# SyncE fetches two of the 128 gathered rows of each tile, token by token, and the second choice of rows moves four turns ahead

## The chip, the cores and the metric

The kernel runs on one core of a Trainium2 chip. The metric is device time in microseconds (us): the median of several runs of the whole program. The core has five instruction streams: TensorE (PE, with its weight loads as PEld), VectorE (DVE), ScalarE (ACT), GpSimd (POOL) and SyncE (SP). SyncE computes nothing; it issues DMAs. "SPq" and "POOLq" in the rows are the instruction queues of SyncE and GpSimd.

## The reference

The input x is 128 graphs of 64 nodes with 128 features. Four residual blocks follow each other, each on a layer-normed input: graph attention, a memory attention, graph messages, a feed-forward layer on the 31 nodes of a graph with the largest router weight. Only the second block is touched:

```
q      = (x @ Wq) for 8 heads
scores, indices = two top-16 of 128 keys per head, all pairs, top 16 of those; softmax
k, v   = sum over the 16 chosen rows of score * keys_table[row], score * values_table[row]
out    = causal attention of q, k, v within the graph, then @ Wo
```

Each token needs 8 heads x 16 rows of the table; a row is a key and a value together, 256 floats (1 KB). There are 131,072 rows.

## The kernel before

8,192 tokens are worked through in 64 tiles of 128 tokens (one token per partition), two tiles per pass of a hardware loop. A tile has 24 turns: 8 heads with three groups of rows each (`ROW_GROUPS`: 5, 6 and 5 rows). In each turn TensorE multiplies the landed rows of one group with diagonal matrices that hold the weights, and sums them in PSUM (`weigh`). Around this, the same turns carry the dense work of the previous tile (attention out, messages, feed-forward) and of the next tile (norms, graph attention, queries, and the choice of its rows). The turn of each of these is written out by hand in constants (`T_SIMS`, `T_KEYS`, `T_PAIRS`, ...). The choice is made for four heads at a time: `keys_first`, `keys_rest` (top 16 of each half), `pair_scores`, `pairs_first`, `pairs_rest`, `pair_rows` and `pair_weights`, which ends by raising `choice_ready` (line 551). The second choice (heads 4 to 7) begins its pairs at turn 20 and ends in turn 23.

GpSimd issues the gathers (lines 380 to 390). For a head it waits for `choice_ready` (heads 0 and 4) and for `kv_done`, the sign that the head four before it has been weighed, since `rows` has four slots. Then it issues 16 indirect DMAs, each of which fetches one row for every one of the 128 tokens:

```
for j in range(j0, j1):
    pool.indirect_dma_start(out=rows[:, slot, j, :], ... in_=table,
        in_offset=IndirectOffsetOnAxis(ap=row_idx[:, t.p, h, j:j + 1], axis=0))
```

SyncE loads x and adj of each tile (lines 324, 325, behind `inputs_used`) and stores the result (line 334, behind `out_ready`). In the loop their DRAM addresses come from registers.

Of the kernel before, what the change touches and what calls it, by code (L numbers as in the profile page):

```python
# [6 lines left out]
ALU = mybir.AluOpType  # L7
ACT = mybir.ActivationFunctionType
AX = mybir.AxisListType
F32 = mybir.dt.float32  # L10
U32 = mybir.dt.uint32
I32 = mybir.dt.int32

P = 128
# [9 lines left out]
SLOTS = 4  # L24
ROW_GROUPS = ((0, 5), (5, 11), (11, TOPK))
NG = len(ROW_GROUPS)
TURNS = H * NG
HALF = HC // 2
QUAD = 4
# [31 lines left out]
class Steps:  # L61
# [16 lines left out]
    def restart(self):  # L78
        self.settle()
        self.eng.sem_clear(self.sem)  # L80
        self.count = 0


def build(nc, x, adj, gat_wT, gat_a, wq_pk, keysT, wq, table, wo, w_msg, w_upd, bias, wr, br, w1, b1, w2, b2, out):
    TILES = x.shape[0] // P
    ctx = ExitStack()
    with ctx:
# [90 lines left out]


        rows = sb("rows", [P, SLOTS, TOPK, 2 * D])  # L180
        diag = sb("diag", [P, 2, TOPK, P])
        kT_sb = sb("kT_sb", [P, 2, P])
        kv_sb = sb("kv_sb", [P, 4, 2 * D])
# [70 lines left out]
        choice_ready = sem("choice_ready")  # L254

        rows_landed = [sems(f"rows_landed{h}_", NG) for h in range(H)]
        pool_go = sem("pool_go")
        diag_ready = sem("diag_ready")
        kv_done = sem("kv_done")
# [46 lines left out]

        T_NORM0, T_PROJECT, T_EDGES, T_SOFTMAX, T_MIX, T_NORM1, T_QUERIES = 1, 2, 3, 4, 5, 6, 7
        T_WO, T_NORM2, T_MESSAGES, T_SUMS, T_NORM3, T_HIDDEN, T_OUT = 4, 9, 10, 11, 12, 13, 15
        T_SIMS = (8, 9, 14, 15)
        T_MORE_QUERIES = (12, 13)  # L310
        T_KEYS = (8, 10, 16, 18)
        T_PAIRS = (12, 20)

        def pair_at(prev, t, turn):

# [5 lines left out]
        @block.sync  # L321
        def _(sp):
            def load(t):
                sp.dma_start(x_in[:, t.p, :], x[bass.ds(t.n * P, P), :]).then_inc(x_loaded[t.p], 16)
                sp.dma_start(adj_in[:, t.p, :], adj[bass.ds(t.n * P, P), :]).then_inc(adj_loaded[t.p], 16)

            def load_after(t):

                sp.wait_ge(inputs_used, t.n + 1)
                load(Tile(t.i + 1, t.p))  # L330

            def store(t):
                sp.wait_ge(out_ready, t.n + 1)
                sp.dma_start(out[bass.ds(t.n * P, P), :], out_sb[:, t.p, :]).then_inc(stored[t.p], 16)

            sp.sem_inc(stored[0], 16)
            sp.sem_inc(stored[1], 16)
            load(Tile(0, 0))
            for dst, src in GAT_CONSTS:
                sp.dma_start(dst, src).then_inc(gat_consts_loaded, 16)  # L340
            sp.wait_ge(consts_made, 1)
            for dst, src in CONSTS:
                sp.dma_start(dst, src).then_inc(consts_loaded, 16)
            load(Tile(0, 1))
            load_after(Tile(0, 0))
            load_after(Tile(0, 1))
            with sp.Fori(0, TILES // 2 - 2) as i:
                load_after(Tile(i + 1, 0))
                store(Tile(i, 0))
                load_after(Tile(i + 1, 1))  # L350
                store(Tile(i, 1))
            for i in range(TILES // 2 - 2, TILES // 2):
                store(Tile(i, 0))
                store(Tile(i, 1))
            for p in range(2):
                sp.wait_ge(stored[p], 16 * (TILES // 2 + 1))

        @block.gpsimd
        def _(pool):
            pool.memset(keys_sb[:, :, :, :], 0.0).then_inc(consts_made, 1)  # L360
            pool.memset(ident[:, :], 0.0).then_inc(consts_made, 1)
            pool.memset(causal[:, :], 0.0).then_inc(consts_made, 1)
            pool.memset(before[:, :], 1.0).then_inc(consts_made, 1)
            pool.memset(neg_edge[:, :], NEG_EDGE).then_inc(consts_made, 1)
            pool.memset(adj_f[:, :, :], 0.0).then_inc(consts_made, 1)
            pool.memset(gat_p[:, :], 0.0).then_inc(consts_made, 1)
            pool.memset(mh_sb[:, D:D + 1], 1.0).then_inc(consts_made, 1)
            pool.iota(place_i[:, :], [[1, CAND]], base=0, channel_multiplier=0).then_inc(consts_made, 1)
            pool.iota(head_i[:, :], [[1, H]], base=0, channel_multiplier=0).then_inc(consts_made, 1)
            pool.wait_ge(consts_made, MEMSETS)  # L370
            pool.affine_select(out=ident[:, :], in_=ident[:, :], compare_op=ALU.not_equal, fill=1.0, base=0,
                               pattern=[[-1, P]], channel_multiplier=1).then_inc(consts_made, 1)
            pool.affine_select(out=before[:, :], in_=before[:, :], compare_op=ALU.is_gt, fill=0.0, base=0,
                               pattern=[[-1, P]], channel_multiplier=1).then_inc(consts_made, 1)
            pool.affine_select(out=causal[:, :], in_=causal[:, :], compare_op=ALU.is_ge, fill=NEG_CAUSAL, base=0,
                               pattern=[[-1, P]], channel_multiplier=1).then_inc(consts_made, 1)

            def gathers(t):
                for h in range(H):
                    slot = h % SLOTS  # L380
                    if h % QUAD == 0:
                        pool.wait_ge(choice_ready, t.n * 2 + h // QUAD + 1)  # L382

                    pool.wait_ge(kv_done, t.n * H + h + 1)  # L384
                    pool.sem_inc(pool_go, 1)  # L385
                    for group, (j0, j1) in enumerate(ROW_GROUPS):
                        for j in range(j0, j1):
                            pool.indirect_dma_start(  # L388
                                out=rows[:, slot, j, :], out_offset=None, in_=table,
                                in_offset=bass.IndirectOffsetOnAxis(ap=row_idx[:, t.p, h, j:j + 1], axis=0),  # L390
                            ).then_inc(rows_landed[h][group], 16)

            with pool.Fori(0, TILES // 2) as i:  # L393
                gathers(Tile(i, 0))
                gathers(Tile(i, 1))

        @block.vector
        def _(dve):
# [144 lines left out]
            def pair_weights(t, d):  # L543
                hs = slice(QUAD * d, QUAD * (d + 1))
                settle()
                mark(V.tensor_tensor(row_idx[:, t.p, hs, :], row_f[:, :, :],
                                     head_row[:, hs].unsqueeze(2).to_broadcast([P, QUAD, TOPK]), ALU.add))
                dve.wait_ge(top_exp, t.n * 2 + d + 1)
                then(V.tensor_reduce(top_sum[:, :], top_e[:, :, :], AX.X, ALU.add))
                then(V.reciprocal(top_rsum[:, :], top_sum[:, :]))  # L550
# [67 lines left out]
            def step(prev, t, nxt):  # L618
                for turn in range(TURNS):
# [16 lines left out]
                        if turn == T_OUT: t_out(prev)  # L636
                    if nxt:
                        if turn == T_SUMS: f_adjacency(nxt)
                        for q in range(4):
                            if turn == T_KEYS[q]: keys_first(nxt, q)  # L640
                            if turn == T_KEYS[q] + 1: keys_rest(nxt, q)
                        for d in range(2):
                            if turn == T_PAIRS[d]: pair_scores(nxt, d)
                            if turn == T_PAIRS[d] + 1: pairs_first(nxt, d)
# [3 lines left out]
                            if turn == T_PAIRS[d] + 3:  # L648
                                pair_rows(nxt, d, 1)
                                pair_weights(nxt, d)  # L650
                own.restart()

            def begin(t):
# [51 lines left out]
        def _(act):  # L705
# [148 lines left out]
            def begin(t):  # L854
# [6 lines left out]
                copy_xnT(t, 1)  # L861
                f_queries(t, 0, 0)
                f_queries(t, 1, 1)
                f_queries(t, 2, 4)
                f_queries(t, 3, 5)
                for d in range(2):
                    top_exps(t, d)
                    if d == 0:
                        for group in range(NG):
                            diagonals(t, 0, group)  # L870
                own.restart()

            def end(t):
# [26 lines left out]
        def _(pe):  # L900
# [10 lines left out]

            def weigh(t, h, group):
                slot, b = h % SLOTS, h % 2
                j0, j1 = ROW_GROUPS[group]
                if group == 0:
                    pe.wait_ge(diag_ready, t.n * H + h + 1)

                    pe.wait_ge(kv_copied, t.n * H + h + 1)
                pe.wait_ge(rows_landed[h][group], (t.n + 1) * (16 * (j1 - j0)))
                acc = ps_kv[b][:, 0:2, :].rearrange("p a b -> p (a b)")  # L920
                for j in range(j0, j1):
                    ins = mm(acc, diag[:, b, j, :], rows[:, slot, j, :], start=j == 0, stop=j == TOPK - 1)
                if j1 == TOPK:
                    ins.then_inc(kv_done, 1)

# [50 lines left out]
            def f_queries(t, part, first=False):  # L976
                if part < 2:
                    pe.wait_ge(xnT_ready[1], t.n + 1)
                    if not first:
                        pe.wait_ge(sim_used, t.n * 4 - 1 + part)  # L980
                else:
                    pe.wait_ge(sim_used, t.n * 4 + part - 1)
                w = wq_pk_sb if part < 2 else wq_sb
                for c in range(4):
                    n = 4 * (part % 2) + c
# [1 line left out]
                ins.then_inc(q_psum, 1)  # L987

            def similarities(t, q):
                pe.wait_ge(q_copied, t.n * 4 + (2, 2, 3, 4)[q])  # L990
                for side in range(2):
                    chunk = 4 * side + q
                    ins = mm(ps_sim[q % 2][:, 2 * side:2 * side + 2, :].rearrange("p a b -> p (a b)"),
# [69 lines left out]
            def begin(t):  # L1063
# [6 lines left out]
                pe.wait_ge(consts_loaded, 16 * len(CONSTS))  # L1070
                f_queries(t, 0, first=True)
                f_queries(t, 1, first=True)
                similarities(t, 0)
                similarities(t, 1)
                f_queries(t, 2)
                f_queries(t, 3)
                similarities(t, 2)
                similarities(t, 3)
                pe.wait_ge(consts_spread, SPREAD)

            def end(t):
# [11 lines left out]

            pe.sem_inc(kv_done, SLOTS)
            pe.sem_inc(kv_copied, 2)
            pe.wait_ge(consts_made, POOL_CONSTS)
            pe.wait_ge(gat_consts_loaded, 16 * len(GAT_CONSTS))
            pe.wait_ge(consts_spread, 2)
# [44 lines left out]
```

## Time and profile before

| | before |
|---|---|
| median of 3 runs | 10374.76 us (10357.35 to 10377.09) |
| profiled execution | 10359.3 us, of it span 10357.1 us |
| busy: POOL / PE / DVE / ACT | 75% / 65% / 42% / 36% |
| gathers | 8192, of 949 ns in the mean |
| mean granted TensorE clock | 0.81 |

The span runs from the first to the last recorded instruction. Busy shares are of the span; instructions that only issue a DMA or move registers don't count as busy.

### The profile page before, as it was taken

The numbers are of one execution on the slowest core, as the hardware profiler recorded it, in microseconds if no ns is written. First come the engines' busy times: TensorE is split into PE (matmuls) and PEld (weight loads), VectorE is DVE, ScalarE is ACT, GpSimd is POOL, SyncE is SP. The second block draws the span as 40 slices with busy tenths as digits, with TensorE's granted clock in tenths as the row PEclk, the third lists the DMA queues.
The fourth block names the chain that finished last, engine by engine and source line by source line (L and its number), as shares of the span: only waits on it lengthen the run. The fifth ranks groups of instructions, "written<-read, shape, count | busy, mean of one in ns | idle before, by whom it ended". The sixth has DMA issues, their size and how long they took to land.

```text
span 10357.1 us, 101225 instructions
## 1 busy us (share of the span) xinstructions
PE 6773.4 (65%) x26176; PEld 5458.2 (53%) x26176; DVE 4336.3 (42%) x20426; ACT 3679.5 (36%) x12801; POOL 7775.2 (75%) x8209
## 2 busy tenths in 40 slices
PE   5666666666666666666666666666666666666665
PEld 4555555555555555555555555555555555555554
DVE  4434434344343443443434434344344343443432
ACT  3333333333333333333333333333333333333332
POOL 6777777777777777777777777777777777777776
PEclk7777877877778788787887888888878888888887
DMA  3333333333333333333333333333333333333333
GB/s 97 106 106 107 107 106 106 107 106 107 106 107 107 106 107 106 107 107 106 107 106 106 107 106 107 107 106 107 106 107 106 106 107 106 106 107 106 106 106 90
DMA packets 425909, 1095.71 MB, mean 106 GB/s; under 512 B 143104, under 2 KB 162688, under 8 KB 425216
## 3 DMA queue, kind: packets, MB, share of 16 engines
q0 software_dynamic: 393216, 1074.27, 36.1%
q1 hardware_dynamic: 32000, 13.45, 0.5%
q8 instruction: 283, 4.64, 0.2%
q14 instruction: 410, 3.36, 0.1%
HBM read 1082.99 MB, written 4.19 MB: 105 GB/s over the span
## 4 chain that ended last, share of the span: by engine, by line
POOL 75%; issue 24%; DVE 0%; PE 0%; POOLq 0%; DMA 0%; ACT 0%; DVEq 0%; ACTq 0%
POOL rows L388 75%; POOLq L384 0%; PE ps_kv L904 0%; DMA rows<-in_table_dram,row_idx 0%; POOLq L385 0%; PE ps_sim L904 0%; PE ps_c L904 0%; PE ps_hid L904 0%; POOLq L382 0%; DVE hid_e L608 0%; POOLq L393 0%; DVE apart L538 0%; DVE row_f L541 0%; PE ps_at L904 0%; DVE left L476 0%
## 5 line engine op out<-in xcount | busy, mean ns | idle before, releaser
L388 POOL DMA_INDIRECT rows<-in_table_dram,row_idx x8192 | 7771.2, 949 | 2539.9 <-issue 2531.4
L904 PE MATMUL ps_kv<-rows,diag 128*128 128x256 f32 x16384 | 5447.7, 498 | 3532.3 <-DMA rows<-in_table_dram,row_idx 3530.9
L904 PEld LDWEIGHTS ps_kv<-rows,diag 128*128 128x128 f32 x16384 | 3988.4, 252 | 4663.8 <-DMA rows<-in_table_dram,row_idx 2406.3
L725 ACT ACTIVATE diag<-ident,row_w 128x128 f32<-128x128 f32 x8192 | 2544.3, 391 | 84.5 <-issue 76.5
L420 DVE TENSOR_TENSOR at_sm<-ps_at,causal 128x256 f32<-128x256 f32 x256 | 108.7, 425 | 2471.9 <-PE ps_at L904 2471.9
L742 ACT ACTIVATE at_p<-at_sm,at_negmax 128x128 f32<-128x128 f32 x512 | 201.3, 394 | 1539.6 <-DVE at_negmax L422 1539.6
L731 ACT COPY kv_sb<-ps_kv 128x256 f32<-128x256 f32 x512 | 189.5, 370 | 1288.7 <-PE ps_kv L904 1288.7
L737 ACT COPY kT_sb<-ps_at 128x256 f32<-128x256 f32 x256 | 95.4, 372 | 1090.9 <-PE ps_at L934 1090.9
L752 ACT COPY at_oT_sb<-ps_at 128x256 f32<-128x256 f32 x256 | 93.9, 367 | 1010.9 <-PE ps_at L904 1010.9
L411 DVE SCALAR_TENSOR_TENSOR ln_c<-ln_r,ln_ve 128x1 f32<-128x1 f32 x256 | 56.2, 220 | 858.2 <-ACT ln_r L712 858.2
L538 DVE TENSOR_TENSOR apart<-ps_pair,top_place 128x640 f32<-128x640 f32 (+1 forms) x256 | 355.7, 1389 | 15.6
L541 DVE TENSOR_REDUCE row_f<-apart 128x32 f32<-128x640 f32 (+1 forms) x256 | 354.9, 1386 | 8.8
L472 DVE MAX8 best<-ps_sim 128x8 f32<-128x128 f32 x1024 | 226.8, 283 | 291.1 <-PE ps_sim L904 291.1
L441 DVE SCALAR_TENSOR_TENSOR edge<-edge_raw 128x64 f32<-128x64 f32 x64 | 14.4, 225 | 647.4 <-ACT edge_raw L765 647.4
L566 DVE TENSOR_SCALAR deg_c<-ps_c 128x1 f32<-128x1 f32 x64 | 10.1, 158 | 653.2 <-PE ps_c L904 653.2
L481 DVE FIND_INDEX8 best_u<-best,ps_sim 128x8 uint32<-128x128 f32 x1024 | 278.6, 290 | 0.8
L476 DVE MATCH_REPLACE8 left<-best,ps_sim 128x128 f32<-128x128 f32 x1024 | 275.5, 280 | 0.0
L493 DVE FIND_INDEX8 best_u<-best,left 128x8 uint32<-128x128 f32 x1024 | 273.0, 284 | 0.0
L904 PE MATMUL ps_sim<-keys_sb,qpT 128*128 128x256 f32 x1024 | 267.8, 385 | 0.7 <-ACT qpT L784 0.7
L608 DVE RECIPROCAL hid_e<-hid_e 128x256 f32<-128x256 f32 x128 | 223.4, 1745 | 0.8 <-ACT hid_e L806 0.8
L489 DVE MAX8 best<-left 128x8 f32<-128x128 f32 x1024 | 218.3, 275 | 0.0
L904 PEld LDWEIGHTS ps_at<-at_pT_sb,kv_sb 128*128 128x128 f32 x1024 | 203.4, 246 | 27.8 <-ACT at_pT_sb L748 0.7
(146 smaller groups left out, 6201.8 us busy)
## 6 DMA issues: line engine op xcount, KB each, us to landing
rows<-in_table_dram,row_idx POOLq DMA_INDIRECT x8192, 2.8
x_in<-in_x_dram SPq DMA_DIRECT2D x64, 64.0 KB, 1.9
out_dram<-out_sb SPq DMA_DIRECT2D x64, 64.0 KB
adj_in<-in_adj_dram SPq DMA_DIRECT2D x64, 32.0 KB
wq_pk_sb<-in_wq_pk_dram SPq DMA_DIRECT2D x1, 512.0 KB, 4.6
keys_sb<-in_keysT_dram SPq DMA_DIRECT2D x2, 256.0 KB, 5.8
wq_sb<-in_wq_dram SPq DMA_DIRECT2D x1, 512.0 KB, 6.5
wo_sb<-in_wo_dram SPq DMA_DIRECT2D x1, 512.0 KB, 7.3
```

Source lines behind the costliest of these rows:

```text
L388: pool.indirect_dma_start(out=rows[:, slot, j, :], out_offset=None, in_=table, in_offset=bass.IndirectOffsetOnAxis(ap=row_idx[:, t.p, h, j ...
L472: mark(V.max(best[:, e, side, 0:8], ps_sim[q % 2][:, c, :]))
L476: mark(V.match_replace(left[:, c, :], best[:, e, side, 0:8], ps_sim[q % 2][:, c, :], NEG_TAKEN))
L481: ins = V.max_index(best_u[:, e, side, 0:8], best[:, e, side, 0:8], ps_sim[q % 2][:, c, :])
L489: mark(V.max(best[:, e, side, 8:16], left[:, c, :]))
L493: mark(V.max_index(best_u[:, e, side, 8:16], best[:, e, side, 8:16], left[:, c, :]))
L538: then(V.tensor_tensor(apart[:, :, :, 0:n], ps_pair[:, QUAD:2 * QUAD, 0:n].unsqueeze(2).to_broadcast([P, QUAD, 8, n]), top_place[:, :, ks] ...
L541: mark(V.tensor_reduce(row_f[:, :, ks], apart[:, :, :, 0:n], AX.X, ALU.min, apply_absolute_value=True))
L608: then(V.reciprocal(hid_e[:, cs, :], hid_e[:, cs, :]))
L725: ins = A.activation(diag[:, h % 2, j, :], ident[:, :], ACT.Copy, scale=row_w[:, t.p, h, j:j + 1])
L742: ins = A.activation(at_p[:, b, :], at_sm[:, b, :], ACT.Exp, bias=at_negmax[:, b:b + 1], accum_out=at_sum[:, b:b + 1])
L904: return T.matmul(out, lhsT, rhs, start=start, stop=stop)
```

## The change

Rows 0 and 1 of head 7 of every tile are no longer gathered by GpSimd. SyncE loads two byte addresses of each token into registers, 128 times a tile, and issues one 1 KB copy for each row into a new double buffer `side`. VectorE makes the byte addresses (`side_at`) beside the row numbers. TensorE weighs the side rows in the last group of head 7, before its own four rows. The groups of head 7 become 5, 5 and 4 rows for GpSimd. The second choice begins at turn 16 instead of 20; the similarities of its keys move from turns 14 and 15 to 11 and 13, and the queries for the attention from 12 and 13 to 20 and 21.

```diff
+SIDE = 2
+ROW_BYTES = 2 * D * 4
+SIDE_HEAD = H - 1
+SIDE_GROUPS = ((SIDE, 7), (7, 12), (12, TOPK))
...
+def pool_groups(h):
+    return SIDE_GROUPS if h == SIDE_HEAD else ROW_GROUPS
...
-        T_SIMS = (8, 9, 14, 15)
-        T_MORE_QUERIES = (12, 13)
-        T_KEYS = (8, 10, 16, 18)
-        T_PAIRS = (12, 20)
+        T_SIMS = (8, 9, 11, 13)
+        T_MORE_QUERIES = (20, 21)
+        T_KEYS = (8, 10, 12, 14)
+        T_PAIRS = (12, 16)
...
+            def side_rows(t):
+                sp.wait_ge(choice_ready, t.n * 2 + SIDE_HEAD // QUAD + 1)
+
+                sp.wait_ge(side_done, t.n + 1)
+                sp.sem_inc(side_go, 1)
+                for q in range(P):
+                    _, picks = nc.values_load_multi_w_load_instructions(
+                        side_at[q:q + 1, t.p, 0:SIDE], engines=(mybir.EngineType.SP,),
+                        min_val=0, max_val=(H * NKEY * NKEY - 1) * ROW_BYTES,
+                        skip_runtime_bounds_check_because="it is made of two keys' numbers and a head's")
+                    for j in range(SIDE):
+                        sp.dma_start(side[q:q + 1, t.p, j, :].bitcast(U8),
+                                     table_bytes[bass.ds(picks[j], ROW_BYTES)].unsqueeze(0)
+                                     ).then_inc(side_landed[t.p], 16)
...
             with sp.Fori(0, TILES // 2 - 2) as i:
                 load_after(Tile(i + 1, 0))
                 store(Tile(i, 0))
+                side_rows(Tile(i + 1, 0))
                 load_after(Tile(i + 1, 1))
                 store(Tile(i, 1))
+                side_rows(Tile(i + 1, 1))
...
-                    for group, (j0, j1) in enumerate(ROW_GROUPS):
+                    for group, (j0, j1) in enumerate(pool_groups(h)):
...
+                if SIDE_HEAD // QUAD == d:
+                    mark(V.tensor_scalar(side_at[:, t.p, 0:SIDE], row_f[:, SIDE_HEAD % QUAD, 0:SIDE],
+                                         float(SIDE_HEAD * NKEY * NKEY), float(ROW_BYTES), ALU.add, ALU.mult))
...
+                if j1 == TOPK and h == SIDE_HEAD:
+                    pe.wait_ge(side_landed[t.p], (t.i + 1) * (16 * P * SIDE))
+                    for j in range(SIDE):
+                        ins = mm(acc, diag[:, b, j, :], side[:, t.p, j, :], start=False, stop=False)
+                    ins.then_inc(side_done, 1)
                 for j in range(j0, j1):
-                    ins = mm(acc, diag[:, b, j, :], rows[:, slot, j, :], start=j == 0, stop=j == TOPK - 1)
+                    ins = mm(acc, diag[:, b, j, :], rows[:, slot, j, :], start=j == first, stop=j == last)
```

## Rows read from the trace of the kernel before

**Rows 1.** The page: span, and busy time of each engine.

```profile
span 10357.1 us, 101225 instructions
PE 6773.4 (65%) x26176; PEld 5458.2 (53%) x26176; DVE 4336.3 (42%) x20426; ACT 3679.5 (36%) x12801; POOL 7775.2 (75%) x8209
```

**Rows 2.** The page: chain that ended last, share of the span by engine.

```profile
POOL 75%; issue 24%; DVE 0%; PE 0%; POOLq 0%; DMA 0%; ACT 0%; DVEq 0%; ACTq 0%
```

**Rows 3.** Groups of GpSimd: busy us, mean ns, idle before and its releasers.

```profile
L388 POOL DMA_INDIRECT rows<-in_table_dram,row_idx x8192 | 7771.2, 949 | 2539.9 <-issue 2531.4 <-PE ps_kv L904 8.5
```

**Rows 4.** Timeline of GpSimd at 1100 us: start, duration, instruction, idle before.

```profile
1100.30 0.95 POOL L388 DMA_INDIRECT rows<-in_table_dram,row_idx  x1 [0.30 <-issue]
1101.55 0.95 POOL L388 DMA_INDIRECT rows<-in_table_dram,row_idx  x1 [0.30 <-issue]
```

**Rows 5.** Timeline of GpSimd and chain: first gather, last gather, what follows it.

```profile
49.82 1.10 POOL L388 DMA_INDIRECT rows<-in_table_dram,row_idx  x1 [45.01 <-issue]
...
10315.00 0.95 POOL L388 DMA_INDIRECT rows<-in_table_dram,row_idx  x1 [0.30 <-issue]
...
10317.80 2.44 PE ps_kv L904 x10
```

**Rows 6.** The tile rows: durations (ns, min/median/max), who waited, landing.

```profile
L904 PE MATMUL ps_kv<-rows,diag x16384: 379/420/797, 57.9 to 10319.8; 128*128 128x256 f32 x200
L388 POOL DMA_INDIRECT rows<-in_table_dram,row_idx x8192: 942/946/1191, 49.8 to 10315.0; - x200
...
  PE ps_kv L904: 3530.9, 1348
...
  POOL rows L388: 8.5, 28
...
DMA to landing us min/median/max: 2.6/2.8/5.1
```

**Rows 7.** Waits of SyncE's queue: us in total, times, longest.

```profile
SPq L324 <- DVEq L463: 8101.5, 62, 173.7
SPq L334 <- DVE out_sb L616: 2126.1, 64, 159.8
```

**Rows 8.** Timeline of SyncE, one load of a tile in the loop.

```profile
1101.51 0.33 SPq L324 DMA_DIRECT2D x_in<-in_x_dram  x1
1102.03 0.33 SPq L325 DMA_DIRECT2D adj_in<-in_adj_dram  x1
```

**Rows 9.** SyncE's instructions of line 325, ns min/median/max.

```profile
L325 SPq DMA_DIRECT2D adj_in<-in_adj_dram x64: 332/333/443, 1.4 to 9766.8; - x64
L325 SPq FUSED_REGOPS  x60: 42/43/43, 299.8 to 9766.7; - x60
L325 SPq MOVE adj_in<-in_adj_dram x60: 29/29/29, 299.8 to 9766.7; - x60
```

**Rows 10.** SyncE's loads of constants (line 343), ns min/median/max.

```profile
L343 SPq DMA_DIRECT2D keys_sb<-in_keysT_dram x2: 627/627/627, 3.3 to 4.0; - x2
...
L343 SPq DMA_DIRECT2D w_msg_sb<-in_w_msg_dram x1: 1558/1558/1558, 5.8 to 5.8; - x1
...
L343 SPq DMA_DIRECT2D wr_col<-in_wr_dram x1: 432/432/432, 8.3 to 8.3; - x1
```

**Rows 11.** A small VectorE instruction on SBUF.

```profile
L426 DVE RECIPROCAL at_rsum<-at_sum x256: 165/166/168, 112.7 to 10324.2; 128x2 f32<-128x2 f32 x128
```

**Rows 12.** Timelines: second choice of two tiles, a load of SyncE.

```profile
70.94 0.22 DVE L551 TENSOR_TENSOR row_w<-top_e,top_rsum 128x64 f32<-128x64 f32 x1
...
5182.76 0.23 DVE L551 TENSOR_TENSOR row_w<-top_e,top_rsum 128x64 f32<-128x64 f32 x1
...
5111.95 0.33 SPq L324 DMA_DIRECT2D x_in<-in_x_dram  x1
```

**Rows 13.** VectorE by stretch: length, busy (instructions), clock, DMA share, GB/s.

```profile
5000.00:5160.40 160.40, 67.91 (x319) 0.83 0.37 107
5107.00:5160.40 53.40, 35.30 (x161) 0.82 0.38 109
5160.40:5184.00 23.60, 16.91 (x81) 0.76 0.36 104
```

**Rows 14.** The page: DMA queues, packets, MB, share of 16 engines.

```profile
q0 software_dynamic: 393216, 1074.27, 36.1%
q1 hardware_dynamic: 32000, 13.45, 0.5%
```

More of the change, by code:

```diff
@@ L11 @@
 U32 = mybir.dt.uint32
+U8 = mybir.dt.uint8
 I32 = mybir.dt.int32
@@ L180, in build @@
         rows = sb("rows", [P, SLOTS, TOPK, 2 * D])
+        side = sb("side", [P, 2, SIDE, 2 * D])
+        side_at = sb("side_at", [P, 2, 4], U32)
+        table_bytes = table.bitcast(U8).flatten()
         diag = sb("diag", [P, 2, TOPK, P])
@@ L256, in build @@
         rows_landed = [sems(f"rows_landed{h}_", NG) for h in range(H)]
+        side_landed = sems("side_landed", 2)
+        side_done = sem("side_done")
+        side_go = sem("side_go")
         pool_go = sem("pool_go")
@@ L345, in _ @@
             load_after(Tile(0, 0))
+            side_rows(Tile(0, 0))
             load_after(Tile(0, 1))
+            side_rows(Tile(0, 1))
             with sp.Fori(0, TILES // 2 - 2) as i:
@@ L349, in _ @@
                 store(Tile(i, 0))
+                side_rows(Tile(i + 1, 0))
                 load_after(Tile(i + 1, 1))
                 store(Tile(i, 1))
-            for i in range(TILES // 2 - 2, TILES // 2):
-                store(Tile(i, 0))
-                store(Tile(i, 1))
+                side_rows(Tile(i + 1, 1))
+            for p in range(2):
+                store(Tile(TILES // 2 - 2, p))
+                side_rows(Tile(TILES // 2 - 1, p))
+            for p in range(2):
+                store(Tile(TILES // 2 - 1, p))
             for p in range(2):
@@ L638, in step @@
                         if turn == T_SUMS: f_adjacency(nxt)
-                        for q in range(4):
-                            if turn == T_KEYS[q]: keys_first(nxt, q)
-                            if turn == T_KEYS[q] + 1: keys_rest(nxt, q)
                         for d in range(2):
@@ L650, in step @@
                                 pair_weights(nxt, d)
+                        for q in range(4):
+                            if turn == T_KEYS[q]: keys_first(nxt, q)
+                            if turn == T_KEYS[q] + 1: keys_rest(nxt, q)
                 own.restart()
@@ L863, in begin @@
                 f_queries(t, 1, 1)
-                f_queries(t, 2, 4)
-                f_queries(t, 3, 5)
                 for d in range(2):
@@ L870, in begin @@
                             diagonals(t, 0, group)
+                f_queries(t, 2, 4)
+                f_queries(t, 3, 5)
                 own.restart()
@@ L913, in weigh @@
                 slot, b = h % SLOTS, h % 2
-                j0, j1 = ROW_GROUPS[group]
+                j0, j1 = pool_groups(h)[group]
+                first, last = pool_groups(h)[0][0], TOPK - 1
                 if group == 0:
@@ L979, in f_queries @@
                     if not first:
-                        pe.wait_ge(sim_used, t.n * 4 - 1 + part)
+                        pe.wait_ge(q_copied, t.n * 4 - 1 + part)
                 else:
-                    pe.wait_ge(sim_used, t.n * 4 + part - 1)
+                    pe.wait_ge(sim_used, t.n * 4 + part + 1)
                 w = wq_pk_sb if part < 2 else wq_sb
@@ L989, in similarities @@
             def similarities(t, q):
-                pe.wait_ge(q_copied, t.n * 4 + (2, 2, 3, 4)[q])
+                if q < 2:
+                    pe.wait_ge(q_copied, t.n * 4 + 2)
+                else:
+                    pe.wait_ge(sim_used, t.n * 4 + q - 1)
                 for side in range(2):
@@ L1072, in begin @@
                 f_queries(t, 1, first=True)
-                similarities(t, 0)
-                similarities(t, 1)
+                for q in range(4):
+                    similarities(t, q)
                 f_queries(t, 2)
                 f_queries(t, 3)
-                similarities(t, 2)
-                similarities(t, 3)
                 pe.wait_ge(consts_spread, SPREAD)
@@ L1095, in _ @@
             pe.sem_inc(kv_copied, 2)
+            pe.sem_inc(side_done, 2)
             pe.wait_ge(consts_made, POOL_CONSTS)
```

## The prediction

> **What bounds the kernel now.** I read the page's busy table first. GpSimd is busy 75% of the span, TensorE 65%, VectorE 42% [rows 1]; a share of 75% alone proves no bound. The chain that ended last does: 75% of it is the gather of line 388, 24% is "issue", time in which GpSimd waited for nothing that is shown [rows 2]. So I went to that line's group: 8,192 gathers of 949 ns, with 2531.4 us of issue ahead of them against 8.5 us of waits for TensorE [rows 3]. The timeline shows the pattern, 0.95 us of work and 0.30 us of gap, whatever else goes on [rows 4]. From the first gather (49.82) to the last (10315.00) are 8,191 steps [rows 5], so one step is 10265.2 / 8191 = 1.2532 us, and a tile of 128 gathers is 160.4 us. After the last one come its landing and 39 us of the last tile's dense work, which ends the span at 10357.1 [rows 1, 5].
>
> Is anything right behind GpSimd? TensorE waited 3530.9 us for gathered rows as matmul alone, while the gathers waited 8.5 us for TensorE in 28 cases [rows 6], 0.30 us each, which is the ordinary gap. GpSimd can run four heads ahead (SLOTS), so a turn of TensorE may slip by tens of us before a gather waits. SyncE is almost idle: 8101.5 + 2126.1 us of waits [rows 7] in 10357. The change gives work to the engine that has time. The question is whether SyncE has enough of it.
>
> **GpSimd's side.** Two gathers of the last head of each tile go: 2 x 64 x 1.2532 = 160.4 us. Nothing is added there. New tile period if GpSimd still bounds: 126 x 1.2532 = 157.9 us. Could the new copies make a gather dearer? At SyncE's copies of x and adj (1101.51 and 1102.03) the gather that ran (1101.55) took 0.95 like its neighbours [rows 4, 8]; its median is 946, its largest 1191 [rows 6]. I take nothing; the upper bound is that the copies put every gather of a tile up to that largest value, 0.245 x 126 = 31 us a tile, which I keep as a rival.
>
> **SyncE's side.** Per token it must load two registers from SBUF and issue two copies. The trace shows a copy by a register's address: a MOVE of 29 ns, then DMA_DIRECT2D of 333 [rows 9]. The two copies of one load start 0.52 us apart [rows 8], of which one FUSED_REGOPS is part (43 ns [rows 9]; with its gap I estimate 0.08). The new address needs no arithmetic, since side_at is already in bytes. A copy is therefore about 0.44 us, two are 0.88. Bounds: from above 0.52 each, 1.04. From below: the copy with 512 pieces (keys) took 627, one with 128 pieces 432 when it followed another [rows 10], so 384 pieces are 0.195 us; a copy of one partition may save 127/384 of that, 0.065, giving 0.375 each, 0.75 for two. That bound is soft: w_msg with 128 pieces took 1.56 us [rows 10], paying for larger ones ahead of it.
>
> The register load is in no row. Lower bound: another queue instruction, 0.029 us [rows 9]. Upper bound: a full transfer from issue to landing, 2.8 us [rows 6]. It is a round trip of two words between a sequencer and SBUF, with no descriptors, so the nearest row is the smallest VectorE instruction that reads and writes SBUF, 0.166 us [rows 11]; I take one such price, 0.17, to two of them, 0.33. A token is 0.88 + 0.17 to 0.33 = 1.05 to 1.21 us, and a tile 134 to 155 us, with some 2 us for the tile's own load, store and semaphores (three copies at 0.44 and the register work). With all low ends it is 0.78, with all high ends 3.8 us a token.
>
> The Trainium skill (DMA: Bandwidth & Descriptors, "Latency and other measured facts") puts a floor of about 600 ns under a register load (`tensor_load`). No row here has one. By that floor a token would be about 1.48 us and the kernel about 12.4 ms, slower; by the rows it stays hidden.
>
> **Where it decides.** SyncE's work is serial: token after token, tile after tile. GpSimd's tile lasts 157.9 us, so SyncE is hidden while 128c + 2 < 157.9, that is while a token's price c is below 1.218 us. My 1.05 to 1.21 lies just inside. If SyncE bounds, the span is: second choice of the first tile at 71 [rows 12], then 64 x (128c + 2), then a tail of 42 us from the last landing as now [rows 5], in sum 241 + 8192c.
>
> **The wait that is added.** TensorE waits for the side rows only in the last group of head 7 (turn 23). The choice for a tile now comes at 5182.8 in a tile that ends near 5198 (SyncE's load at 5111.95, turn 11, and 13 turns of 6.7 us) [rows 12]. Four turns sooner is 5156, and the last turn of the next tile lies at about 5349: 191 us of window for 134 to 157 us. Without the move 166 would remain. Behind this wait stand TensorE's next turns, and behind those GpSimd with its four slots. SyncE's next load and store are queued behind 256 copies; the x they load is used more than a tile later, the output buffer is written again two tiles later, so they are hidden.
>
> **The turns moved.** VectorE is busy 67.91 of 160.40 us. The stretch into which the second choice moves has 35.30 us in 53.40, and the stretch after it, where that choice stands now, 16.91 [rows 13]. Together 52.2 in 53.4: VectorE will run some us late there, and TensorE's turns behind the attention's maxima with it. The four slots cover that. Value: nothing; without the cover the price would be a few us a tile. One tiny VectorE instruction (side_at) and two extra matmuls' worth of order are likewise hidden, except that the last tile's final group grows from five rows to six: one matmul, 0.42 us [rows 6]. The DMA engines are at 36.1% and 0.5% for the two queues [rows 14]; the 2 x 128 KB of a tile merely change queue.
>
> **Sum.** Span 10357.1 - 160.4 + 0.4 = 10197.1. The profiled execution took 10359.3, 2.2 around its span, so 10199; the median of the runs is 10374.8, 15.5 above it, and would give 10215. I state the middle, 10207, own range 10,190 to 10,225.
>
> **Rivals.**
> A. *GpSimd stays the bound, SyncE hidden*: 10207. For it: the rows that price a copy at 0.44 us. Chance 0.56.
> B. *SyncE becomes the bound*, because the load stalls its queue for longer than 0.34 us. This is the case on the other side. If a load costs as much as a copy, 0.44, then c = 1.32 and the time is 241 + 10,813 = 11,054; each further 0.1 us adds 819. For it: the margin is 10 ns to 0.17 us a token, and no row shows a load. Against it: the register instructions of SyncE that the rows show cost 29 and 43 ns [rows 9]. Chance 0.34. The floor of the Trainium skill's page above is the strong form of this rival.
> C. *The copies slow the gathers.* 16,384 copies and their completions share engines and ports with the descriptors. It decides at 160.4 / 8064 = 20 ns a gather; with 31 us a tile it would reach 12.2 ms. Against: the undisturbed gather above. Chance 0.06, mostly between 10,250 and 11,000.
> D. *The price falls into the narrow gap*, c about 1.22 to 1.24, or late turns of VectorE eat the gain: within 0.2% of before. Chance 0.04.
>
> **How the numbers follow.** About 0.2% (21 us) is what a measurement of this kernel can tell from no change. Faster is A and a sliver of C: 0.57. Same is D: 0.04. Slower is B and most of C: 0.39. The range begins at A's low end, 10,190, and must reach into B to leave out no more than 2 in 10: to c = 1.36, 11,380.
>
> **What would show it.** Right: gathers 1.25 us apart with 126 a tile, SyncE waiting for the choice in every tile, stores 157.9 us apart, a token's copies within 1.21 us. B: SyncE's copies without a pause, TensorE's last weigh waiting for side, gathers with long waits for TensorE. C: DMA_INDIRECT over 950 ns while SyncE copies. What would make me wrong first is the load's price, the one term without a row.

## The result and the profile after

The changed kernel takes 12497.6 us (median of 4 runs, 12473.35 to 12521.77) against 10374.3 of the kernel before: 1.2047 times as long, with an interval of 1.2033 to 1.2062. The forecast was 10,207 us, and the range ended at 11,380. It is slower by a fifth, in the way that the prediction called rival B: SyncE became the bound, and a register load costs far more than the prediction took for it.

The page of the changed kernel, in the order of [rows 1 to 3]: span and busy times, the chain that ended last by engine and by line, and the group of gathers (line 425 is the old 388; line 349 is SyncE's register load, 354 its copy, 944 the helper through which most matmuls go).

```profile
span 12494.5 us, 142372 instructions
PE 5511.5 (44%) x26176; PEld 4704.9 (38%) x26176; DVE 4307.2 (34%) x20490; ACT 3684.0 (29%) x12801; POOL 7662.3 (61%) x8081
...
SPq 86%; issue 13%; DVE 1%; PE 0%; ACT 0%; POOL 0%; DMA 0%; POOLq 0%; DVEq 0%; ACTq 0%
SPq L349 49%; SPq L354 36%; SPq L365 0%; SPq L340 0%; SPq L341 0%; PE ps_c L944 0%; DVE apart L575 0%; DVE row_f L578 0%; PE ps_hid L944 0%; PE ps_kv L944 0%; PE ps_sim L944 0%; SPq L380 0%; DVE left L513 0%; DVE best_u L530 0%; DVE best_u L518 0%
...
L425 POOL DMA_INDIRECT rows<-in_table_dram,row_idx x8064 | 7658.4, 950 | 4703.1 <-issue 2483.7 <-PE ps_kv L944 2219.4
```

The chain has changed hands: GpSimd's 75% and its issue gaps are gone from it, SyncE's queue holds 86%, and of it the register loads (line 349) 49% and the copies (line 354) 36%. A gather costs what it did, 950 ns against 949 [rows 3]; what is new is 2219.4 us in which gathers wait for TensorE, against 8.5. The span grew by 2137.4 us although 128 gathers, 160.4 us, are gone; so 2297.8 us have to be explained, and this wait is 2219.4 of them.

Who holds TensorE? First its waits (total us, times, longest), then those of SyncE's queue, as in [rows 7]:

```profile
PE ps_kv L944 <- DMA side<-in_table_dram: 5624.8, 64, 91.8
PEld ps_kv L944 <- DMA side<-in_table_dram: 5506.1, 62, 92.2
```

```profile
SPq L347 <- DVE row_w L591: 50.4, 1, 50.4
SPq L365 <- DVE out_sb L656: 39.6, 1, 39.6
SPq L340 <- DVEq L500: 6.7, 1, 6.7
```

In every one of the 64 tiles TensorE waits for the side rows, 88 us in the mean. SyncE waited over 10,200 us before and now 97, in three single waits (the second number of each line; a few others sum to 2 us): in all other tiles it finds its choice, input and output ready when it comes to them. The timeline shows its period, and the chain around 5000 us the inside of a token (start, duration; the chain leaves out the shorter pieces, the second copy among them):

```profile
5100.17 0.36 SPq L340 DMA_DIRECT2D x_in<-in_x_dram  x1
5100.72 0.36 SPq L341 DMA_DIRECT2D adj_in<-in_adj_dram  x1
5101.37 0.36 SPq L365 DMA_DIRECT2D out_dram<-out_sb  x1
5102.71 190.10 SPq L354 DMA_DIRECT2D side<-in_table_dram  x256
5293.09 0.36 SPq L340 DMA_DIRECT2D x_in<-in_x_dram  x1
```

```profile
5002.32 0.73 SPq L349
5003.14 0.26 SPq L354
5003.77 0.73 SPq L349
5004.60 0.26 SPq L354
```

A tile is 192.9 us, of which 190.1 run from the first to the last of the 256 copies. A token takes 1.45 us in these lines and 1.49 in the mean (190.1 / 128): half of it is the load alone. The instructions of SyncE by line (ns, min/median/max):

```profile
L349 SPq TENSOR_LOAD <-side_at x8192: 637/747/942, 70.3 to 12450.9; - x200
L354 SPq MOVE side<-in_table_dram x16384: 29/29/43, 71.0 to 12452.1; - x200
L354 SPq DMA_DIRECT2D side<-in_table_dram x16384: 217/259/323, 71.1 to 12452.2; - x200
```

### The profile page after: what moved, and what is told of

It reads as the page before. It is cut to its first block, busy times and chain, and to the rows that moved or that the text cites. A ratio compares the mean times of both kernels' runs of the same rounds, so it can differ in the third digit from the quotient of the medians.

```text
span 12494.5 us, 142372 instructions
## 1 busy us (share of the span) xinstructions
PE 5511.5 (44%) x26176; PEld 4704.9 (38%) x26176; DVE 4307.2 (34%) x20490; ACT 3684.0 (29%) x12801; POOL 7662.3 (61%) x8081
## 3 DMA queue, kind: packets, MB, share of 16 engines
q1 hardware_dynamic: 64768, 30.30, 1.0%
## 4 chain that ended last, share of the span: by engine, by line
SPq 86%; issue 13%; DVE 1%; PE 0%; ACT 0%; POOL 0%; DMA 0%; POOLq 0%; DVEq 0%; ACTq 0%
SPq L349 49%; SPq L354 36%; SPq L365 0%; SPq L340 0%; SPq L341 0%; PE ps_c L944 0%; DVE apart L575 0%; DVE row_f L578 0%; PE ps_hid L944 0%; PE ps_kv L944 0%; PE ps_sim L944 0%; SPq L380 0%; DVE left L513 0%; DVE best_u L530 0%; DVE best_u L518 0%
## 5 line engine op out<-in xcount | busy, mean ns | idle before, releaser
L425 POOL DMA_INDIRECT rows<-in_table_dram,row_idx x8064 | 7658.4, 950 | 4703.1 <-issue 2483.7
L944 PE MATMUL ps_kv<-rows,diag 128*128 128x256 f32 x16128 | 4122.2, 410 | 460.6 <-DMA rows<-in_table_dram,row_idx 228.5
L944 PEld LDWEIGHTS ps_kv<-rows,diag 128*128 128x128 f32 x16128 | 3279.1, 209 | 1003.1 <-ACT diag L765 275.3
L944 PE MATMUL ps_kv<-side,diag 128*128 128x256 f32 x256 | 132.7, 674 | 5624.8 <-DMA side<-in_table_dram 5624.8
L944 PEld LDWEIGHTS ps_kv<-side,diag 128*128 128x128 f32 x256 | 75.1, 324 | 5662.0 <-DMA side<-in_table_dram 5506.1
L993 PE MATMUL ps_at<-ident,at_pn 128*128 128x128 f32 x512 | 128.1, 338 | 539.1 <-DVE at_pn L464 539.1
L828 ACT ACTIVATE top_e<-top_d 128x64 f32<-128x64 f32 x128 | 32.8, 256 | 990.9 <-DVE top_d L565 990.9
L993 PEld LDWEIGHTS ps_at<-ident,at_pn 128*128 128x128 f32 x512 | 63.6, 160 | 620.0 <-DVE at_pn L464 613.4
L944 PE MATMUL ps_c<-w_sb,hid_g 128*128 128x128 f32 x512 | 151.6, 449 | 255.6 <-DVE hid_g L649 255.6
```

The costliest lines, as they stand in the source:

```text
L425: pool.indirect_dma_start(out=rows[:, slot, j, :], out_offset=None, in_=table, in_offset=bass.IndirectOffsetOnAxis(ap=row_idx[:, t.p, h, j ...
L944: return T.matmul(out, lhsT, rhs, start=start, stop=stop)
```

## The experiments

The theory under test: SyncE's queue runs its instructions one after the other, the register load blocks it, and the kernel takes the time of the slower of two queues, GpSimd's (1.2532 us a gather) and SyncE's. Rivals: the many small copies slow the gathers; the moved turns cost time; the loads overlap with the copies, so that the copies are what holds SyncE. The kernel before, on the same chips, took 10,358 to 10,360 us.

**Copies without loads.** The same 256 copies of 1 KB a tile, but from fixed addresses. The kernel leaves out the choice for these two rows, so what it weighs there isn't what the layer asks for, and it stands for its time alone.

```diff
-                    _, picks = nc.values_load_multi_w_load_instructions(side_at[q:q + 1, t.p, 0:SIDE], ...)
                     for j in range(SIDE):
-                        sp.dma_start(side[...], table_bytes[bass.ds(picks[j], ROW_BYTES)].unsqueeze(0))
+                        at = (SIDE_HEAD * NKEY * NKEY + q * SIDE + j) * ROW_BYTES
+                        sp.dma_start(side[...], table_bytes[at:at + ROW_BYTES].unsqueeze(0))
```

> Of the change only the register loads are left out: SyncE makes the same 256 copies of 1 KB a tile, but from fixed addresses, so the values of rows 0 and 1 of head 7 are those of fixed table rows. Theory (SyncE's queue bounds the changed kernel, and 0.75 us of each token's 1.50 us is the register load): a token is two copies, at most 0.70 us, a tile about 90 us, so GpSimd bounds again with 126 gathers: 10,197 us by the span before less 160, up to 10,215 by the medians, ratio 0.985. Rival (the many small copies slow the gathers or the DMA engines): copies come closer together than in the changed kernel, so a gather lengthens beyond 950 ns and the time stays above 10,374 us.

Measured: 10204.6 us, ratio 0.9852 (0.9835 to 0.9868). SyncE's timeline and the gathers' durations in this kernel:

```profile
5094.87 75.84 SPq L351 DMA_DIRECT2D side<-in_table_dram  x256
```

```profile
L422 POOL DMA_INDIRECT rows<-in_table_dram,row_idx x8064: 942/946/1235, 49.8 to 10158.2; - x197
```

256 copies pass in 75.8 us, 0.296 each, and the median gather stays at 946 ns [rows 6]. The copies don't slow the gathers, though they come at 2.5 times the rate of the changed kernel. Once the loads are gone, 155 of the 160 us of the two gathers are gained.

**One row on the side.** `SIDE = 1`.

> One row on the side instead of two: one register is loaded and one copy made per token, GpSimd gathers 127 rows a tile. Theory: a load of 0.60 to 0.77 us with one copy of 0.33 to 0.37 is 0.93 to 1.14 us a token, 119 to 146 us a tile, below GpSimd's 127 x 1.2532 = 159.2 us, so the side work is hidden and the gain is one gather a tile, 80 us: 10,294 us, ratio 0.992. Should a token cost over 1.23 us, SyncE still bounds and the kernel is slower than 10,374 us. Rival (copies disturb the gathers): half of the copies, half of the loss seen, about 11,400 us.

Measured: 10282.7 us, ratio 0.9926 (0.991 to 0.9943). A load of one register, and a tile's 128 tokens:

```profile
L349 SPq TENSOR_LOAD <-side_at x8192: 429/505/698, 71.3 to 10183.0; - x200
```

```profile
5135.65 114.52 SPq L354 DMA_DIRECT2D side<-in_table_dram  x128
```

0.90 us a token: hidden, and the gain is 77 us, of the 80 that one gather a tile is worth. The second register of a load costs 0.24 us (0.505 to 0.747).

**The moved turns alone.** No side rows, `pool_groups` returns `ROW_GROUPS`.

> Only the moved turns of the change: similarities, keys, pairs and attention queries at their new turns, no side rows, GpSimd gathers all 128. Theory: VectorE and TensorE have slack behind GpSimd's four slots, so 10,374 us within 20. Rival (VectorE piles up and its late turns are part of the 2,123 us): clearly over 10,400 us.

Measured: 10359.7 us, ratio 1.0001 (0.9991 to 1.001). The moved turns cost no time, as the prediction said. What they bring is less than it took, as shown below.

**Addresses side by side, four tokens to a load.**

```diff
+                sp.dma_start(side_far[t.p, :, :], side_at[:, t.p, 0:SIDE]).then_inc(side_moved, 16)
+                sp.wait_ge(side_moved, (t.n + 1) * 32 - 16)
+                sp.dma_start(side_row[0:1, t.p, :, :], side_far[t.p, :, :].unsqueeze(0)).then_inc(side_moved, 16)
+                sp.wait_ge(side_moved, (t.n + 1) * 32)
...
-                for q in range(P):
+                for q0 in range(0, P, BATCH):
                     _, picks = nc.values_load_multi_w_load_instructions(
-                        side_at[q:q + 1, t.p, 0:SIDE], ...)
+                        side_row[0:1, t.p, q0:q0 + BATCH, :], ...)
...
```

> The same two rows on the side, but the byte addresses of a tile are first brought into one partition (a copy to DRAM and one back, some 5 us a tile), and SyncE then loads eight registers, four tokens' addresses, with one instruction. Theory F (a register load costs a fixed 0.75 us whatever the count): 0.19 us a token for loads and 0.70 for copies, a tile 121 us, hidden, 10,215 us, ratio 0.985. Theory R (the price is per register, 0.37 us): 1.45 us a token as before, a tile about 190 us plus the 5, about 12,500 us. In between, the time tells the price per register: hidden below 0.14 us each.

Measured: 10202.9 us, ratio 0.985 (0.9834 to 0.9867): 157 of the forecast 160 us, with the rows fetched by their computed addresses. Loads of eight registers:

```profile
L358 SPq TENSOR_LOAD <-side_row x2048: 684/784/1032, 77.7 to 10106.5; - x187
L364 SPq DMA_DIRECT2D side<-in_table_dram x16384: 221/228/541, 78.5 to 10109.7; - x200
```

Eight registers cost 0.784 us where two cost 0.747. That spoke for a nearly fixed price, and the next expectations were built on it.

**Three rows on the side**, four and eight tokens to a load (`SIDE = 3`, `BATCH = 4` and 8).

> Three rows on the side, addresses in one partition, four tokens (12 registers) to a load. By the kernel with two rows a load of eight registers took 0.78 us and a copy 0.32 us from start to start. Theory (whichever of the two queues is slower sets the time, and the load is nearly a fixed price when its registers lie side by side): SyncE needs 32 x (0.82 + 12 x 0.32 + 0.04) = 150 us, with 8 to 9 us for its other work 159 us a tile, against GpSimd's 125 x 1.2532 = 156.7: just bound by SyncE, about 10,320 us. Rival (price per register, at the 0.1 us each that the eight would give): 1.2 us a load, 171 us a tile, about 11,080 us.

> The same with eight tokens (24 registers) to a load. Theory: 16 x (0.95 + 24 x 0.32) = 138 us, with the rest 147 us a tile, below 156.7: hidden again, two gathers' gain of the two-row kernel and one more, 10,203 - 80 = 10,123 us, ratio 0.977. Rival (price per register 0.1 us): 2.4 us a load, 161 + 9 = 170 us a tile, about 11,000 us.

Measured: 10953.2 us, ratio 1.0573 (1.0558 to 1.0588), and 10510.6 us, ratio 1.0145 (1.013 to 1.0159). Both expectations missed. SyncE bounds in both: in the first by far more than the 2 us a tile that were expected, in the second where it was expected to be hidden. The loads of 12 and of 24 registers, one line of each kernel:

```profile
L358 SPq TENSOR_LOAD <-side_row x2048: 907/1008/1247, 77.6 to 10900.0; - x187
```

```profile
L358 SPq TENSOR_LOAD <-side_row x1024: 1576/1677/1913, 76.4 to 10449.4; - x171
...
5106.98 0.36 SPq L344 DMA_DIRECT2D x_in<-in_x_dram  x1
5114.97 151.52 SPq L364 DMA_DIRECT2D side<-in_table_dram  x384
5269.99 0.36 SPq L344 DMA_DIRECT2D x_in<-in_x_dram  x1
```

A register adds 0.056 us to a load, both from 8 to 12 and from 12 to 24. With eight tokens to a load a tile is 163.0 us in SyncE's queue, above GpSimd's 156.7. Neither the fixed price nor 0.1 us a register was right; that the slower queue sets the time held.

**One register loaded twice.** The kernel with one row, with a second, identical load ahead.

> The kernel with one row on the side, in which each token's register is loaded twice; the second load's value is used. Copies as before, one a token. Theory (the blocking load is the cost): a token is 2 x 0.505 + 0.33 plus gaps, about 1.40 us, 0.52 more than with one load, so SyncE bounds a kernel that was hidden: 241 + 8192 x 1.40 = 11,700 us. Rival (it is the copies that hold SyncE, the load overlaps with them): no change from 10,283 us.

Measured: 10282.5 us, no change, in one run. It decides nothing: the trace has 8192 loads, as many as without the second one, so a load whose value nobody uses isn't in the program that ran.

**Three rows with the old turns.**

> As the kernel with three rows and eight tokens to a load, but with the old turns: the second choice ends about 27 us later. Theory (only the sum of a tile's work in SyncE's queue counts, as long as it ends inside the window of about 166 us, and GpSimd's four slots cover some lateness): equal to that kernel within 0.2%. Rival (the window is the limit, so the four turns are needed once the side work takes most of a tile): slower than that kernel by up to some us a tile, 0.5% or more.

Measured: 10507.6 us against 10510.6: equal. Since SyncE bounds in both by its throughput, this says only that lateness of the choice costs nothing there.

**Two loads of one register a token**, both used.

```diff
-                    _, picks = nc.values_load_multi_w_load_instructions(side_at[q:q + 1, t.p, 0:SIDE], ...)
                     for j in range(SIDE):
+                        _, picks = nc.values_load_multi_w_load_instructions(side_at[q:q + 1, t.p, j:j + 1], ...)
...
-                                     table_bytes[bass.ds(picks[j], ROW_BYTES)].unsqueeze(0)
+                                     table_bytes[bass.ds(picks[0], ROW_BYTES)].unsqueeze(0)
```

> The changed kernel with each token's two addresses loaded by two instructions of one register, each ahead of its copy; both values are used. Theory (loads block SyncE's queue, a load of one register takes 0.505 us and with its copy 0.895 us, as in the kernel with one row): 1.79 us a token, 241 + 8192 x 1.79 = 14,900 us. Rival (the number of registers sets the price, not the number of loads): 0.75 us a token for both as before, about 12,500 us. Rival (loads overlap with the copies): no more than 12,500 us.

Measured: 15076.2 us in one run. This is what the doubled load was meant to show: with the same copies and the same addresses, 8192 more loads cost 2579 us. Two loads of 0.505 are 0.263 more than one of 0.747, which makes 2154 of them; the other 0.05 us a token are an instruction more and its gap. The loads overlap neither with the copies nor with each other. The load line:

```profile
L350 SPq TENSOR_LOAD <-side_at x16384: 427/505/772, 71.4 to 15030.9; - x200
```

**Four registers to a token's load**, two of them used.

> The changed kernel with four registers to a token's load instead of two; two of the four are used, VectorE makes two more addresses in the same instruction. Theory L (price linear in the registers, 0.26 + 0.24 us each, as one register at 0.505 and two at 0.747 us say): 1.23 us a load, 0.48 more than now, 12,497 + 3,960 = about 16,400 us. Theory W (from four registers on a load is read as a block, 0.34 + 0.056 us each, as 8, 12 and 24 registers at 0.78, 1.01 and 1.68 us say): 0.56 us, 0.19 less than now, about 10,950 us.

Measured: 11004.4 us in one run, 1493 us less than the changed kernel for loading more:

```profile
L349 SPq TENSOR_LOAD <-side_at x8192: 462/565/745, 70.1 to 10959.3; - x200
```

Theory W's price holds: 0.565 against its 0.56. The saving, 0.182 us a load, times 8192 is 1491 us, which is the whole difference. Copies, turns and gathers are the same in both kernels, so the time follows the load's duration alone.

**Two rows in even tiles, three in odd ones**, eight tokens to a load, with new and with old turns (`SIDES = (2, 3)`).

> Two rows on the side in even tiles, three in odd ones, eight tokens to a load. Theory (the slower of the two queues over a pair of tiles sets the time, as a tile's copies may run longer than one tile's time): SyncE needs 163 us for three rows and about 115 for two, 278 a pair, against GpSimd's 251 x 1.2532 = 314.6: hidden, 10,203 - 40 = 10,163 us, ratio 0.981. Rival (every single tile must fit in 157 us): the odd tiles add some 6 us each, 10,300 us or more.

> As the kernel with two and three rows, with the old turns. From the choice to the last turn of the next tile there are then about 166 us instead of 191, and three rows take 152 after the choice. Theory (it still fits, with GpSimd's four slots behind it): 10,163 us, the same within 0.2%. Rival (the late copies hold TensorE at its last group, and through it the gathers): slower than with the new turns by 0.3% or more.

Measured: 10163.4 us, ratio 0.9812 (0.9795 to 0.9828), and 10167.9 us, ratio 0.9817 (0.9801 to 0.9834). The first is the fastest kernel here, 1.9% below the one before. Its timeline of SyncE, over a tile of two rows and one of three:

```profile
5082.20 0.37 SPq L344 DMA_DIRECT2D x_in<-in_x_dram  x1
...
5094.56 103.95 SPq L365 DMA_DIRECT2D side<-in_table_dram  x256
...
5233.06 0.33 SPq L353 DMA_DIRECT2D side_far<-side_at  x1
...
5240.87 152.47 SPq L365 DMA_DIRECT2D side<-in_table_dram  x384
5396.67 0.37 SPq L344 DMA_DIRECT2D x_in<-in_x_dram  x1
```

The three-row tile takes 163.6 us (5233.06 to 5396.67), more than the 156.7 of GpSimd's 125 gathers, yet it is hidden: the pair counts, and it takes 314.5 us (5082.20 to 5396.67), which is GpSimd's time for 251 gathers. The old turns cost 4 us in 10,163, 0.04%, well inside either interval.

## Why the prediction was wrong, step by step

**What bounds the kernel now**: right. With the loads gone or made cheap, each gather taken off a tile of GpSimd's gave about 1.2 us (the kernels of 10204.6, 10202.9, 10282.7 and 10163.4 us).

**GpSimd's side**: right. Of the 160.4 us the two kernels in which SyncE is hidden gained 155 and 157. Rival C is refuted by the copies from fixed addresses.

**SyncE's copy**: too dear, on the safe side. Two copies with their MOVEs and gaps take 0.72 us (1.45 less 0.73) to 0.74 (1.49 less 0.75) and not 0.88; that is about the soft lower bound, 0.75. A copy of one partition is 0.259 us against 0.333 for 128.

**The register load**: this step failed. The prediction took "the nearest row", a VectorE instruction of 0.166 us, once or twice, and so 0.17 to 0.33 us for a load; it measured 0.747. That is 0.42 to 0.58 too little, so a token's price c was 1.49 and not 1.05 to 1.21. The likeness was wrong: the load holds SyncE's queue for 4.5 times as long as that VectorE instruction takes. The break-even stood at a load of 0.34 us, and the measured one is over twice that. The Trainium skill (DMA: Bandwidth & Descriptors, "Latency and other measured facts") puts a floor of about 600 ns under such a load. The trace agrees in size and not in the floor: the medians are 505 ns for one register, 747 for two, 565 for four. With the 0.88 of the copies the prediction estimated 12.4 ms from it, close to the 12.5 measured, and in part by luck: the load was 0.15 us dearer than that, and the copies 0.14 cheaper.

**Where it decides**: right. The formula 241 + 8192c gives 12,447 us with 1.49, against a span of 12,494. (Its tail of 42 us runs from the start of the last gather, not from its landing.) The kernels on either side of the line fell as it says: 0.90 us a token hidden, 1.49 not; a queue of 163 us in every tile not hidden, the same in every second tile hidden.

**The wait that is added**: the window of 191 us (193 by its own 5156 and 5349) was too wide, and nothing hung on it. It counts four turns as 27 us. With the moved turns alone the second choice ends at 5171.1 where it ended at 5183.0 [rows 12], 12 us sooner: the prediction named a lateness of VectorE there and didn't take it off the window; and with two rows and four tokens to a load, where SyncE is hidden, 169 us pass from the choice to the weighing of the side rows. The end of the choice in the kernel with the moved turns, then the choice and the weighing in the other:

```profile
5170.88 0.23 DVE L583 TENSOR_TENSOR row_w<-top_e,top_rsum 128x64 f32<-128x64 f32 x1
```

```profile
5093.77 0.23 DVE L601 TENSOR_TENSOR row_w<-top_e,top_rsum 128x64 f32<-128x64 f32 x1
...
5263.13 1.13 PE L954 MATMUL ps_kv<-side,diag 128*128 128x256 f32 x4 [1.67 <-DMA rows<-in_table_dram,row_idx]
```

In the changed kernel the throughput came first: a tile of 192.9 us is late whatever the window. The one place where the turns show is the last pair of kernels. With the old turns TensorE waits for side rows in half of the tiles, with the new ones never, and the gathers don't feel it (7.3 us of waits):

```profile
PE ps_kv L955 <- DMA side<-in_table_dram: 178.9, 32, 8.0
POOL rows L436 <- PE ps_kv L955: 7.3, 24, 0.3
```

**The turns moved**: right, they cost nothing that shows (ratio 1.0001).

**The range**: it reached into rival B up to a load of 0.48 us, since it took the typical case of B from a load as dear as a copy. The same mis-sized load put its end too low. It left out the 12.4 ms that stood in its own working. Rival B had the right mechanism and too small a price as well: 11,054 us against 12,498.

## What to carry to other kernels

Work given to an idle queue is hidden only while the sum of its instructions, the blocking ones above all, stays below the period of the queue that bounds; write that break-even price down first, and when a term near it has no row, don't let the range end just behind it. Here a queue that had waited for over 98% of the span became the bound through one 0.75 us instruction, 128 times a tile. Where the addresses of many small copies come from registers, lay them side by side and load those of several tokens with one instruction: that alone turned 1.20 times the time into 0.985.

## What the runs showed that I had not expected

- The price of a register load from SBUF by the number of registers, medians: 1: 505 ns, 2: 747, 4: 565, 8: 784, 12: 1008, 24: 1677. Two are dearer than four. From four on it is 0.34 us + 0.056 for each register. Why is open: no run tells apart the count and where the words lie (one, two and four lay in each token's own partition, the rest in partition 0), and the count is what the code asks for, as the trace doesn't show how many registers a load fills.
- A copy of 1 KB to one partition passes SyncE's queue every 0.296 us from a fixed address. From a register it is 0.32 us from start to start (median, two rows and four tokens to a load), and 0.37 between the two copies of a token in the changed kernel, whose page counts 64,768 packets on SyncE's queue against 32,000 [rows 14]: two for each of the 16,384 copies.
- TensorE's mean granted clock was 0.717 of full speed in the changed kernel and 0.827 in the fastest. TensorE idled more in the slower one (44% busy). The lower clock isn't what cost the time there: SyncE's queue sets it, and in the whole span that queue waited 97 us for others.
